# Mixture of experts: dense products over all tokens, or routed tokens in 128-slot blocks

**Trace summary.** How to read it: one execution, slowest core, us unless ns; L and a number is a source line. 1 busy time by engine, 2 the same in 40 slices (tenths; PEclk the granted TensorE clock), 3 DMA queues, 4 the chain that set the end, 5 groups by cost and what they waited for, 6 DMA issues and landing times. The chain is left out here.

```text
span 3715.4 us, 48548 instructions
## 1 busy us (share of the span) xinstructions
PE 2837.6 (76%) x14276; PEld 1151.3 (31%) x14276; DVE 2269.6 (61%) x6437; ACT 1229.2 (33%) x2406; POOL 265.6 (7%) x308
## 2 busy tenths in 40 slices
PE   4767676676767678677767658888888888888887
PEld 1322232232223223223322223333333333333333
DVE  5666666666666666666666446665656655666664
ACT  1432442342244234224423413333333333333332
POOL 1110111011011011101101000000000000000000
PEclk8878887886888778788877769998999989998999
DMA  2000100010010000001000020000000000000000
GB/s 74 30 18 21 35 19 24 28 34 17 21 35 16 27 28 30 21 20 35 16 27 26 7 63 13 16 16 16 16 16 16 16 16 16 16 14 13 15 16 12
DMA packets 88214, 84.74 MB, mean 23 GB/s; under 512 B 6796, under 2 KB 81596, under 8 KB 84924
## 3 DMA queue, kind: packets, MB, share of 16 engines
q1 hardware_dynamic: 64680, 69.78, 6.1%
q10 hardware_dynamic: 23412, 13.78, 1.3%
HBM read 57.85 MB, written 25.69 MB: 22 GB/s over the span
## 5 line engine op out<-in xcount | busy, mean ns | idle before, releaser
L1115 DVE CUSTOM_DVE_ANT_0 scanned<-front,future_key 128x256 bf16<-128x256 f32 (+3 forms) x1536 | 673.1, 487 | 193.8 <-PE front L656 184.7
L867 ACT ACTIVATE probs<-back 128x512 f32<-128x512 f32 x960 | 521.3, 596 | 313.7 <-PE back L637 308.9
L656 PE MATMUL front<-k_stack,q_stack 48*128 48x256 bf16 (+7 forms) x1536 | 243.7, 363 | 418.1 <-DVE row_max L1115 254.8
L626 PE MATMUL experts_sum<-hidden_e,we_down 128*128 128x512 f32 x768 | 466.9, 693 | 4.9 <-DVE hidden_e L1100 4.9
L565 PE MATMUL front<-xnT,we_gate 128*128 128x512 f32 x768 | 449.0, 668 | 15.1 <-DVE row_max L1115 8.7
L565 PE MATMUL front<-xnT,we_up 128*128 128x512 f32 x768 | 420.8, 631 | 27.9 <-DVE row_max L1115 13.7
L686 PE MATMUL back<-q_stack,k_stack 51*128 51x384 bf16 (+7 forms) x1536 | 221.9, 339 | 184.4 <-ACT probs L867 150.3
L1088 DVE SCALAR_TENSOR_TENSOR gated_e<-gated_e,front 128x512 f32<-128x512 f32 x384 | 263.8, 687 | 139.8 <-PE front L565 103.8
L1100 DVE TENSOR_TENSOR hidden_e<-gated_e,front 128x512 f32<-128x512 f32 x384 | 261.6, 687 | 107.8 <-PE front L565 59.8
L1084 DVE SCALAR_TENSOR_TENSOR gated_e<-gated_e,front 128x512 f32<-128x512 f32 x192 | 131.3, 684 | 293.5 <-ACT gated_e L813 291.7
L656 PEld LDWEIGHTS front<-k_stack,q_stack 48*128 48x128 bf16 (+1 forms) x1536 | 70.7, 97 | 699.8 <-issue 428.6
(11 more groups left out here) (177 smaller groups left out, 3198.9 us busy)
## 6 DMA issues: line engine op xcount, KB each, us to landing
qk_scratch<-parts SPq DMA_DIRECT2D x32, 384.0 KB, 2.9
q_stack<-qk_scratch SPq DMA_DIRECT2D x32, 192.0 KB
k_stack<-qk_scratch SPq DMA_DIRECT2D x32, 192.0 KB
x_in<-in_x SPq DMA_DIRECT2D x16, 256.0 KB, 18.9
q_stack<-qk_scratch SPq DMA_DIRECT2D x32, 128.0 KB
k_stack<-qk_scratch SPq DMA_DIRECT2D x32, 128.0 KB
x_res<-in_x SPq DMA_DIRECT2D x16, 256.0 KB, 3.3
between<-x_out ACTq DMA_DIRECT2D x16, 256.0 KB, 3.7
```

Source lines behind the costliest of these rows:

```text
L626: pe.matmul(SUM.tile[:], we_down[:, e, :], hidden_e[:, e % 2, :], start=(e == 0), stop=last)\
L656: mm = pe.matmul(pair[side].tile[:, c * wide:c * wide + keys], q, k, start=True, stop=True)
L867: act.activation(probs[:, g % 2, 2 * q + side, :], back[use].tile[:], ACT.Exp)\
L1115: last = dve.tensor_tensor_reduce(scanned[:, side, c * (T // count):c * (T // count) + keys], src[:, c, 0:keys], future_key[:, T - keys:], ...
```

**Starting point.**

| what | value |
|---|---|
| median of 3 runs | 3717.69 us (3711.14 to 3725.29) |
| profiled execution, its own time | 3717.19 us |
| its span in the profile | 3715.4 us |
| TensorE busy | 2837.6 us (76%) |
| VectorE busy | 2269.6 us (61%) |
| ScalarE busy | 1229.2 us (33%) |
| GpSimd busy | 265.6 us (7%) |
| maximum scans, VectorE | 673.1 us, 1536 of 487 ns |
| store of the query and key parts, issue to landing | 2.9 us |
| mean granted TensorE clock | 0.846 of full speed |

**Task.**

```python
probs = softmax(xt @ router_w); topw, topi = top_k(probs, 2)
g  = silu(einsum('td,edh->eth', xt, ew1)) * einsum('td,edh->eth', xt, ew3)
eo = einsum('eth,ehd->ted', g, ew2)
moe_out = sum(topw[:, :, None] * take_along_axis(eo, topi[:, :, None], axis=1), axis=1)
...
scores = where(causal, q @ k.T, -inf); attn = softmax(scores) @ v
```

**Modification.** The experts work on routed tokens alone. The router's choices are ranked (now in both layers), every expert gets whole blocks of 128 slots, and GpSimd scatters the normalised tokens with eight indirect transfers into a slot array in DRAM, which is loaded back as blocks (15 in layer 0, 23 in layer 1, always all of them). A table in DRAM gives each block's expert; TensorE loads it into registers, which address the weights. Four blocks at a time are transposed, multiplied (gate and up in one product of 256 columns), gated, transposed and multiplied by the down weights, and stored to DRAM. In the next iteration GpSimd gathers each token's two results with eight indirect transfers, and VectorE weights and adds them. In the plan the whole maximum pass stands ahead of the blocks, and the front stage has four PSUM banks in place of three and the sum's.

```diff
+def expert_blocks(layer, experts):
+
+    return 2 * 512 // BLOCK + experts - 1
+
+
+def expert_steps(blocks):
+
+    quads, pairs = -(-blocks // 4), -(-blocks // 2)
+    out = []
+    for m in range(quads):
+        out.append(("disp", m))
+        if m:
+            out += [("eh", m - 1)]
+        out += [("eg", n) for n in range(2 * m, min(2 * m + 2, pairs))]
+        if m:
+            out += [("ed", m - 1)]
+    return out + [("eh", quads - 1), ("ed", quads - 1)]
+
+
 def plan_of(layer, heads, experts, ffn_units):
 
 
...
+    states_after = 1 - layer
+
+    front_a = [("xnT",), ("router",), ("qk",), ("rank",), ("scatter",), ("split",), ("v",)]
+    front_a += [("mix", n) for n in range(3)] if layer == 0 else []
+    front_b = [("stacks",)]
+    front_b += [("max", n) for n in range(len(max_pairs(heads)))]
+    front_b += expert_steps(expert_blocks(layer, experts))
+    front_b += [("max_split",)]
+    front_b += ([("keep",)] if layer == 0 else []) + [("norm",), ("max_rows",)]
+    front_b += ([("rwkv_proj",)] if layer == 0 else []) + [("max_load",)]
 
 
...
+        xs = eo = sb("xs", [P, NBLK, C])
+        xeT = sb("xeT", [P, 2, 4, P])
...
+            banks = {"front": 4, "back": 3}[stage]
+            slots = [Slot(psum(f"{stage}{n}"), sem(f"{stage}{n}_full"), sem(f"{stage}{n}_taken"), order[n::banks])
+                     for n in range(banks)]
+            return {use: slots[n % banks] for n, use in enumerate(order)}, slots
 
...
+                def slots_load():
+
+                    last = ("disp", QUADS - 1)
+                    later(row, sp, front[last].full, (row - 1) * front[last].per_row + front[last].uses.index(last) + 1)
+                    stand(sp)
+                    later(row, sp, eo_stored, row * 16 * QUADS)
+                    stand(sp)
+                    sp.wait_ge(scattered, row * 16 * 2 * NB + 16 * 2 * NB)
+                    for n, (b0, b1) in enumerate(LOADS):
+                        sp.dma_start(xs[:, b0:b1, :],
+                                     xs_dram[b0 * BLOCK:b1 * BLOCK].rearrange("(b p) c -> p b c", p=BLOCK))\
+                            .then_inc(xs_loaded[n], 16)
+
...
-                return {"next": {"norm": norm}, "front": {"stacks": stacks, "max_load": max_load},
+                return {"next": {"norm": norm}, "front": {"scatter": table_load, "v": slots_load, "ed": outputs_store, "stacks": stacks,
+                                                       "max_load": max_load},
...
+                def turn_slots(m):
+                    if m == 0:
+                        pe.wait_ge(table_loaded, row * 16 + 16)
+                        stand(pe)
...
+                    for n, (b0, b1) in enumerate(LOADS):
+                        if b0 == 4 * m:
+                            pe.wait_ge(xs_loaded[n], row * 16 + 16)
+                    slot = front[("disp", m)]
+                    slot.claim(pe, row, ("disp", m))
+                    for b in blocks_of(m):
+                        mm = pe.transpose(slot.tile[:, (b % 4) * P:(b % 4 + 1) * P], xs[:, b, :], ident[:])
+                    mm.then_inc(slot.full, 1)
+
+                def gate_up(n):
+                    m = n // 2
+                    if n % 2 == 0:
+                        front[("disp", m)].drawn(pe, row, ("disp", m))
+                    slot = front[("eg", n)]
+                    slot.claim(pe, row, ("eg", n))
+                    stand(pe)
+                    for b in range(2 * n, min(2 * n + 2, NBLK)):
+                        mm = pe.matmul(slot.tile[:, (b % 2) * 2 * P:(b % 2 + 1) * 2 * P], xeT[:, m % 2, b % 4, :],
+                                       we_flat[:, bass.ds(offsets[b], 2 * P)], start=True, stop=True)
+                    mm.then_inc(slot.full, 1)
+
+                def turn_hidden(m):
+                    for n in range(2 * m, min(2 * m + 2, PAIRS)):
+                        front[("eg", n)].drawn(pe, row, ("eg", n))
+                    slot = front[("eh", m)]
+                    slot.claim(pe, row, ("eh", m))
+                    for b in blocks_of(m):
+                        mm = pe.transpose(slot.tile[:, (b % 4) * P:(b % 4 + 1) * P], hidden_e[:, m % 2, b % 4, :], ident[:])
+                    mm.then_inc(slot.full, 1)
+
+                def down(m):
+                    front[("eh", m)].drawn(pe, row, ("eh", m))
+                    slot = front[("ed", m)]
+                    slot.claim(pe, row, ("ed", m))
+                    stand(pe)
+                    for b in blocks_of(m):
+                        mm = pe.matmul(slot.tile[:, (b % 4) * P:(b % 4 + 1) * P], hiddenT[:, m % 2, b % 4, :],
+                                       we_flat[:, bass.ds(offsets[b] + 2 * P, P)], start=True, stop=True)
+                    mm.then_inc(slot.full, 1)
 
...
+                def draw_quad(name, m, dst):
+                    n = min(4, NBLK - 4 * m)
+                    draw((name, m), dst[:, 0:n, :], tokens(front[(name, m)].tile[:], n))
+
+                def gate_pair(n):
+                    slot = front[("eg", n)]
+                    slot.filled(act, row, ("eg", n))
+                    if n >= 2:
+                        front[("eg", n - 2)].drawn(act, row, ("eg", n - 2))
+                    blocks = min(2, NBLK - 2 * n)
+                    src = slot.tile[:].rearrange("p (b u h) -> p b u h", b=2, u=2)[:, 0:blocks, 0, :]
+                    act.activation(tanh_g[:, n % 2, 0:blocks, :], src, ACT.Tanh, scale=0.5).then_inc(tanh_e_ready, 1)
+
+                def draw_outputs(m):
+                    draw_quad("ed", m, eo[:, 4 * m:min(4 * m + 4, NBLK), :])
 
...
+                def scatter():
+                    pool.wait_ge(slots_ready, row + 1)
+                    later(row, pool, xs_loaded[-1], row * 16)
+                    for n in range(len(LOADS) - 1):
+                        later(row, pool, xs_loaded[n], row * 16)
+                    stand(pool)
+                    for i in range(NB):
+                        for k in range(2):
+                            pool.indirect_dma_start(xs_dram, bass.IndirectOffsetOnAxis(ap=slot_to[:, i, k:k + 1], axis=0),
+                                                    xn[:, i, :], None).then_inc(scattered, 16)
+
...
+                def gather():
+                    pool.wait_ge(recalled, row + 1)
+                    pool.wait_ge(eo_stored, row * 16 * QUADS + 16 * QUADS)
+                    later(row, pool, combined, row)
+                    stand(pool)
+                    for i in range(NB):
+                        for k in range(2):
+                            pool.indirect_dma_start(got[:, i, k, :], None, eo_dram,
+                                                    bass.IndirectOffsetOnAxis(ap=slot_from[:, i, k:k + 1], axis=0))\
+                                .then_inc(gathered, 16)
 
...
+                def slots_of_choices():
+
...
                     slot = front["rank"]
                     slot.filled(dve, row, "rank")
...
+                    ranks = slot.tile[:, 0:NB * 2 * E].rearrange("p (i n) -> p i n", i=NB)
+                    link(dve.tensor_copy(total[:].rearrange("p k e -> p (k e)"),
+                                         slot.tile[:, NB * 2 * E:(NB + 1) * 2 * E]))
...
+                    link(dve.tensor_tensor(places[:], places[:], first[:], ALU.mult))
+                    link(dve.tensor_reduce(slot_f[:], places[:], AX.X, ALU.add))
+                    later(row, dve, scattered, row * 16 * 2 * NB)
+                    dve.tensor_copy(slot_to[:], slot_f[:]).then_inc(slots_ready, 1)
...
+                    later(row, dve, table_loaded, row * 16)
+                    dve.tensor_scalar(block_at[:], block_n[:], float(E - 1), float(3 * P), ALU.min, ALU.mult)\
+                        .then_inc(table_ready, 1)
+                    if layer == 0:
+                        weigh(first[:])
+                    else:
+
...
+                def gate_pair(n):
+                    slot = front[("eg", n)]
+                    blocks_n = min(2, NBLK - 2 * n)
+                    src = slot.tile[:].rearrange("p (b u h) -> p b u h", b=2, u=2)
+                    t = tanh_g[:, n % 2, 0:blocks_n, :]
+                    dve.wait_ge(tanh_e_ready, row * PAIRS + n + 1)
+                    link(dve.scalar_tensor_tensor(out=t, in0=t, scalar=1.0, in1=src[:, 0:blocks_n, 0, :],
+                                                  op0=ALU.add, op1=ALU.mult))
+                    b = 2 * n % 4
+                    dve.scalar_tensor_tensor(out=hidden_e[:, (n // 2) % 2, b:b + blocks_n, :], in0=t, scalar=0.5,
+                                             in1=src[:, 0:blocks_n, 1, :], op0=ALU.mult, op1=ALU.mult)\
+                        .then_inc(slot.taken, 1)
 
...
+                def recall():
+                    later(row, dve, gathered, row * 16 * 2 * NB)
+                    dve.tensor_copy(slot_from[:], slot_f[:]).then_inc(recalled, 1)
+                    link(dve.tensor_copy(w_back[:], w_front[:]))
+
```

(106 more changed lines are left out.)

238 lines of the change are left out of this document (127 added, 111 removed).

**Outcome.** The edit cost 14.3% of the run time.

The kernel with routed tokens takes 4250.99 us (median of 4 runs, 4243.79 to 4265.13) against 3719.57 us before: 531 us more, a ratio of 1.1435 with a 95% interval of 1.1398 to 1.1473. It is slower, and lies above the range of the prediction.

A forecast was written before the change was run, and what follows sets the result against it. TensorE bound the kernel before; afterwards no engine is full and the chain decides. Sixteen rows of +1 us (layer 1) and +7 us (layer 0) give 3718 + 130 = 3850 us, range 3590 to 4130.

The forecast's parts named there:

- both orders: Both layers: VectorE's maximum scans and TensorE's expert work run in sequence, and the sync queue waits for eight scatters before the stacks.
- 1 us a row in layer 1: Layer 1: a row estimated at 94 us against about 93 us before, nothing won, entered as +1 us a row.
- no engine would be full any more: Whole kernel: with dense experts gone from TensorE, no engine is full and the chain decides the time.
- The price of the blocks on TensorE: Routed blocks on TensorE: about 1.1 us each, 25 us for layer 1's 23 and 17 us for layer 0's 15.
- Eight scatters in 12 us: Layer 1: scatter takes 12 us, between one landing of 2.9 us and eight in turn, 23 us.
- scatters would land within 5 us: Faster side: scatters landing under attention steps and blocks at TensorE's pace save 11 us a layer 1 row, about 3540 us.
- Eight us for the stacks: Layer 1: moving the query and key stacks, after the scatter and before the scans, takes 8 us.
- Thirteen us from the tokens to the slots: Layer 1, start of a row: 13 us from normalised tokens to slots.
- The scans: Layer 1: VectorE's maximum scans with back steps between take 23 us.
- Blocks: Layer 1: the expert blocks with their hand-offs take 30 us.
- the last stretch: Layer 1, end of a row: rows of maxima and the next norm take 8 us.
- "About 7 us a row lost": Layer 0: units filling the stacks' wait gone, VectorE's scans double with 16 heads, blocks behind them: about 7 us a row.

**Why the prediction came out as it did.**

The prediction was 3850 us, within 3590 to 4130; measured were 4251 us. The direction was right, the size was not.

The main cause of the loss is the order of the work, not its amount. With every scatter, gather and block kept and only orders changed, the kernel took 3668 us: 583 us less than the routed kernel as first measured, and 1.4% less than the kernel before. Two orders are at fault.

The first is that of the sync queue. The stacks that the maxima need stood behind a wait for eight scatters, and the load of the next input behind the stores of the blocks. With the one wait moved behind the stacks the routed kernel took 4031 us, 220 us less; with the load of the next input moved forward too (and the split of queries and keys, which changed nothing measurable) it took 3927 us, 324 us less.

The second is that of the plan, in which the maxima run whole and the blocks come behind them, so that neither fills the waits of the other. The blocks put back between the maxima gave another 260 us, down to 3668 us. With dense experts and no routing, the maxima put first cost 297 us in the kernel before (4019 us), so this order costs time without any scatter. How much each order is worth depends on which is mended first, and the plan was not changed with the queue left as it was: 324 and 260 us are shares in this sequence alone.

The prediction had named both orders: maxima and blocks in sequence, and the sync queue waiting for the scatters ahead of the stacks. What failed is their price. It allowed 1 us a row in layer 1, where 12.8 were lost, and 7 us in layer 0, where 20.3 were lost; sixteen rows of the differences, 11.8 and 13.3 us, are the 401 us between forecast and measurement.

- That no engine would be full any more, and that the chain of waits would set the time, was right. TensorE's busy share fell from 76 to 57%, VectorE's from 61 to 47%, and the time rose.
- The price of the blocks on TensorE, 1.1 us each by products and transposes of the same shape, was right: gate and up, down and both transposes are busy for 732.6 us in 608 blocks, 1.2 us each.
- Eight scatters in 12 us was right: 12.6 us from the first start to the last landing. That scatters would land within 5 us, the way to the faster side, did not come about.
- Eight us for the stacks, from the scatter's landing to the first maximum, was the worst term of layer 1: 18.2 us. The slot load goes out first (2.0 us), the store of the parts takes 6.0 us beside it, twelve loads are issued in 7.5 us, and the last lands 2.7 us later. The prediction does not say what the 8 us were made of; in the kernel before, with no slot load beside it, such a store landed in 2.9 us in layer 0, and the issue of the twelve loads alone took 7.6 us.
- Thirteen us from the tokens to the slots were 19.7 us. The ranks stand behind attention scores and projections in TensorE's order, and VectorE waits 8.9 us for them. The scans went the other way, 13.9 us against 23. Blocks (32.9 against 30) and the last stretch (8.4 against 8) were near. Together a row of layer 1 took 106.7 us, not 94.
- "About 7 us a row lost" in layer 0 was the largest miss: 20.3 us. In two rows compared stretch by stretch (129.6 us before, 153.6 us after), the time from the issue of the stacks' loads to the first maximum is 26.0 us with dense units in it and 24.4 us without, so taking the units out of that wait gained next to nothing. The time up to the last scores grew by 3.7 us, the maxima shrank by 6 us, and the blocks added 28.3 us. The prediction named these parts and gave a sum without a price for any of them; the stretches of the kernel before, which show what the units had filled, were not priced one by one.
- The lower clock, 0.678 after 0.846, comes with the waits. Raised to 0.728 by products that nobody needs, it gave nothing back (4257 us), and the kernel of 3668 us ran at 0.750. That a share of the loss hangs on the clock is not excluded.

Open is what is left in layer 0, where the best routed kernel takes 137.5 us a row against 130.7 before. So is what the block table's two transfers cost, which still stand ahead of the store of the parts: with the split moved forward, the parts of a row of layer 1 lay ready for 5.9 us behind them.

**What to carry to other kernels.**

Before work is taken off a full engine, look at which waits that work fills: the saving counts only where the work itself ends the wait, and in this kernel moving the same dense work to another place cost 297 us. A wait at the head of an in-order queue holds back everything behind it, so a transfer that the next step needs at once should not stand behind one that waits for a long chain; once one such wait is moved, look for the next in the same queue. Price each stretch of a row by what ends it, and not the engines' sums, and set the bounds of a stretch by the first instruction that had to wait.

**What the runs showed of the hardware.**

- One indirect scatter of 128 rows of 512 bytes takes 1183 ns of GpSimd on average, with 0.3 us to the next, and lands a median of 2.4 us after its issue; the gather takes 981 ns and 2.5 us.

  The Trainium skill's page "DMA: Bandwidth & Descriptors", in the section on the anatomy of one DMA of the gpsimd path, fits one DMA of that path with 2.0 us and the bytes at 436 GB/s, an estimate of 2.15 us for these 64 KB; the measured 2.4 us is close to it.

- Transfers issued close together took longer here than alone. The store of the query and key parts of layer 0 (384 KB, median) took 5.8 us to land with the slot load issued about 1.1 us ahead of it, 3.0 us with the slot load behind it. The second part of the slot load (448 KB) then stood behind the stacks' loads and took a median of 14.7 us instead of 5.9.
- The twelve loads of the stacks are slow for their size. In layer 0 (1.5 MB in all) the first product that needs them came 26.0 us after the first issue in the kernel before, 24.4 us in the routed kernel and 27.4 us with the slot load moved behind them; in layer 1 (384 KB in all) it came after 10.3 us in the routed kernel.
- VectorE's 128x1024 subtraction in layer 0's split took 2161 to 2169 ns in 15 rows of the kernel before, with GpSimd's mixing running beside it, and 1224 ns in the first row, where the mixing had ended before. After the change it took 1224 to 1226 ns, where GpSimd was issuing scatters instead.
- TensorE at work in a wait is no guarantee of the clock after it. Fed with four products during the wait for the tokens (busy for 5.08 of 5.1 us), it had a granted clock of 1.00, the level of 2.4 GHz, for the first scores 3.5 us later. The clock was 0.60 over the router's products and 0.50, the level of 1.2 GHz, over the next 5.4 us, in which the scores wait for ScalarE; it came back to 1.00 for 3.2 us behind the projections of queries and keys (TensorE busy for all of 3.6 us), and was 0.50 again after them.
